# Local attention: the value projection issued after the value products instead of between the turned queries and keys

## The chip, the cores and the metric

The kernel runs on one core of one Trainium2 chip. The metric is device time in microseconds (us) of one execution, the median of the runs shown. The core's engines work in parallel and each runs its own instructions in order: TensorE (PE; PEld is its weight load), VectorE (DVE), ScalarE (ACT), GpSimd (POOL), and SyncE (SP), which issues DMAs here. They wait for each other on semaphores, written in the code as `wait_ge`.

## The reference, cut to what matters

The program is four levels of a small mixed network in float32, width 128, over 8 x 256 tokens as the kernel tiles them. Two of its eight parts are stacks of local attention layers, each followed by a gated feed-forward block: 2 layers with 8 heads and windows of 64 tokens (level 1), and 6 layers with 16 heads and windows of 32 tokens (level 2). One such attention layer is, for level 2:

```python
qkv = shift_tokens(x) @ Wqkv
q, k, v = jnp.split(qkv, 3, -1)                    # to 16 heads of 64
q = l2norm(q) * qs;  k = l2norm(k) * ksc           # then rotated (cos, sin, scale)
bk2, bv2 = (look(bk), look(bv))                    # this window and the one before it
sim = jnp.einsum('bhwie,bhwje->bhwij', bq, bk2) * QK_SCALE
attn = jax.nn.softmax(jnp.where(mask, -jnp.finfo(sim.dtype).max, sim), -1)
out = jnp.einsum('bhwij,bhwje->bhwie', attn, bv2)
x = out.reshape(b, n, INNER) @ Wo + x
```

## The kernel before, in words

`local_stack` (line 2572) loops over the layers of a level, at run time. In each it runs `local_attention` (L1215) and then the feed-forward block. All that the change touches is in `local_attention`, in the program of TensorE (`tensor`).

A **unit** is 128 tokens of one batch and 8 heads: N is 16 units in a layer of level 1 and 32 in a layer of level 2. The work is a software pipeline, written out by hand: in step s, TensorE projects the queries, keys and values of unit s, turns (transposes) the queries and keys of unit s-3 and computes their scores (TL = 3), turns the probabilities of unit s-5 and multiplies them with the values (XL = 5), and turns the output of unit s-6 (OL = 6). In every second step from s = 8 on it also projects the outputs of two units back to width 128 (`project_out`, L1358).

Level 2 is called **narrow** here (window 32, and `narrow` is true), level 1 **wide**. In a step of each, TensorE issues in this order before the change:

- narrow: query projection (L1280), `project_out` in every second step, turned probabilities (L1301), key projection (L1280), turned queries (L1287), **value projection (L1280)**, turned keys (L1294), the mask written to the score banks (L1309), value products `weigh` (L1341), scores (L1319), turned output (L1351);
- wide: query projection, `project_out`, first half of the probabilities, key projection, second half of the probabilities (L1301 twice), **value projection**, turned queries, mask, turned keys, value products, scores, turned output.

A float32 projection is one line in the program and two matmul records of 512 columns in the trace; the 32 value products and 32 scores of a narrow unit are 64 records each, each with a weight load.

Everything that is turned goes through one bank of PSUM, TURN. `bank_free` makes each turn wait until ScalarE has copied the one before it out of that bank. The copies are L1448 (probabilities, with the exponential), L1455 (queries), L1463 (keys) and L1488 (output); L1442 squares a projection and L1472 (wide) or L1477 (narrow, four instructions) keeps the projected values. The value projection and `project_out` share the bank V. ScalarE's own order in a step is: square of the queries, exponentials, square of the keys (wide: then the second exponentials), turned queries, turned keys, kept values, turned output. Only waits and this order tie ScalarE to TensorE.

Of the kernel before, what the change touches and what calls it, by code (L numbers as in the profile page):

```python
# [45 lines left out]
class Stage:  # L46
# [20 lines left out]
    def sem(self, name):  # L67
        if name not in self.sems:
            self.sems[name] = self.ctx.enter_context(self.nc.semaphore(f"{self.tag}_{name}"))
        return self.sems[name]  # L70
# [16 lines left out]
def cols(i, width, size=None):  # L87

    return bass.ds(i * width, size or width)
# [1125 lines left out]
def local_attention(core, st, heads, window, wqkv, wo, tab, mask):  # L1215
# [9 lines left out]
    sem = st.sem  # L1225
# [3 lines left out]
    Q, K, V, TURN, SCORES, OUT = 0, 1, 2, 3, 4, 6  # L1229
# [28 lines left out]
    TL, XL, OL = 3, 5, 6  # L1258
# [11 lines left out]
    def tensor(pe):  # L1270
# [7 lines left out]
        def project(u, kind, bank, name):  # L1278
            b, g, t = units[u]
            pe.matmul(psum[:, bank, :], hT[:, b % 2, cols(t, P)], wqkv[:, cols(kind * G + g, BANK)],  # L1280
                      start=True, stop=True).then_inc(sem(name), 1)

        def turn_q(u):
            pe.wait_ge(sem("q_unit"), u + 1)
            bank_free("q", u)
            for j in range(4):
                mm = pe.transpose(psum[:, TURN, cols(j, P)], qn[:, 0, u % 2, cols(j, P)], ident[:, :])  # L1287
            mm.then_inc(sem("q_turned"), 1)

        def turn_k(u):  # L1290
            pe.wait_ge(sem("k_unit"), u + 1)
            bank_free("k", u)
            for j in range(4):
                mm = pe.transpose(psum[:, TURN, cols(j, P)], qn[:, 1, u % 2, cols(j, P)], ident[:, :])  # L1294
            mm.then_inc(sem("k_turned"), 1)

        def turn_probs(u, i):
            pe.wait_ge(sem("centred"), u + 1)
            bank_free(("probs", "probs2")[i], u)
            for j in range(4):  # L1300
                mm = pe.transpose(psum[:, TURN, cols(j, P)], sp[:, u % 2, cols(4 * i + j, P)], ident[:, :])  # L1301
            mm.then_inc(sem("probs_turned"), 1)

        def open_scores(u):
            b, g, t = units[u]
            if u >= 1:
                pe.wait_ge(sem("centred"), u)
            for e in range(2):
                pe.matmul(psum[:, SCORES + e, 0:4 * KW], ident16[:, :], over(band[:, t, :], [0, 4], [1, KW]),  # L1309
                          start=True, stop=False, skip_group_check=True)  # L1310

        def scores(u):
            b, g, t = units[u]
            pe.wait_ge(sem("kT"), u + 1)
            for j in range(4):
                for w in range(NW):
                    for e in range(2):
                        rows = slice(DH * e, DH * e + DH)
                        mm = pe.matmul(psum[W * w:W * w + W, SCORES + e, cols(j, KW)],  # L1319
                                       qT[rows, u % 2, j, cols(w, W)],  # L1320
                                       kT[rows, (u // 2) % 2, j, t * P + W * w:t * P + W * w + KW],
                                       start=False, stop=True, skip_group_check=True)
            mm.then_inc(sem("scores"), 1)

        def weigh(u):
            b, g, t = units[u]
            r = u % RING
            pe.wait_ge(sem("probs"), FLIPS * (u + 1))
            pe.wait_ge(sem(f"vb{r}"), moves(t) * 16 * (u // RING + 1))
            if u >= 1:  # L1330
                pe.wait_ge(sem("o"), u)
            for j in range(4):
                for w in range(NW):
                    for e in range(2):
                        src = va if w % 2 == 1 else vb
                        at = (2 * j + e) * (DH + 1)
                        rows, key = slice(0, P), (2 * j + e) * P
                        if narrow:
                            at = ((w // 2) * 4 + j) * (DH + 1)
                            rows, key = slice(DH * e, DH * e + DH), j * P  # L1340
                        mm = pe.matmul(psum[W * w:W * w + W, OUT + e, cols(j, DH + 1)],  # L1341
                                       prT[rows, u % 2, key + W * w:key + W * w + W],
                                       src[rows, r, at:at + DH + 1],
                                       start=True, stop=True, skip_group_check=True)
            mm.then_inc(sem("weighed"), 1)

        def turn_out(u):
            pe.wait_ge(sem("o"), u + 1)
            bank_free("out", u)
            for j in range(4):  # L1350
                mm = pe.transpose(psum[:, TURN, cols(j, P)], o[:, u % 2, cols(j, P)], ident[:, :])  # L1351
            mm.then_inc(sem("o_turned"), 1)

        def project_out(j):
            g = units[2 * j][1]
            pe.wait_ge(sem("oT"), 2 * j + 2)
            for i in range(4):
                mm = pe.matmul(psum[:, V, 0:LEN], wo[:, 4 * g + i, :], oT[:, j % 2, i, :],  # L1358
                               start=(i == 0), stop=(i == 3))
            mm.then_inc(sem("out"), 1)  # L1360

        for s in range(N + OL + 1):
            new, turned, old, done = s < N, 0 <= s - TL < N, 0 <= s - XL < N, 0 <= s - OL < N
            if new:
                b = units[s][0]
                if b == 0:
                    pe.wait_ge(sem("first_shifted"), 2)
                else:
                    pe.wait_ge(sem("shifted"), 2 * b)
                if s >= 1:  # L1370
                    pe.wait_ge(sem("q_rotated"), s)
                project(s, 0, Q, "q")
            if s > OL and (s - OL) % 2 == 0:
                pe.wait_ge(sem("v"), min(s, N))
                if s - OL >= 4:
                    pe.wait_ge(sem("added"), (s - OL) // 2 - 1)
                project_out((s - OL) // 2 - 1)
            if old:
                turn_probs(s - XL, 0)
            if new:  # L1380
                if s >= 1:
                    pe.wait_ge(sem("k_rotated"), s)
                project(s, 1, K, "k")
            if old and not narrow:
                turn_probs(s - XL, 1)
            if turned and narrow:
                turn_q(s - TL)
            if new:
                if s >= 1:
                    pe.wait_ge(sem("v"), s)  # L1390
                if s - OL >= 2:
                    pe.wait_ge(sem("added"), (s - OL) // 2)
                project(s, 2, V, "v_in")
            if turned:
                if narrow:
                    turn_k(s - TL)
                    open_scores(s - TL)
                else:
                    turn_q(s - TL)
                    open_scores(s - TL)  # L1400
                    turn_k(s - TL)
            if old:
                weigh(s - XL)
            if turned:
                scores(s - TL)
            if done:
                turn_out(s - OL)

    def moves(t):
        if narrow:  # L1410
            return 4
        return 2 if t == 1 else 1
# [248 lines left out]
    with st.block() as block:  # L1661
        block.tensor(tensor)
        block.vector(vector)
        block.gpsimd(gpsimd)
        block.scalar(scalar)
        block.sync(sync)
# [1009 lines left out]
```

## Time and profile before

| | us |
|---|---|
| median of 3 runs | 3948.66 (3946.6 to 3957.44) |
| the profiled execution | 3946.9 |
| its span | 3945.1 |
| TensorE busy | 3382.6 (86% of the span) |
| VectorE busy | 2243.5 (57%) |
| ScalarE busy | 1747.0 (44%) |
| GpSimd busy | 1563.6 (40%) |
| the six narrow attention layers | about 250 each, from 1250.7 to 3238 with their feed-forward blocks between |
| the two wide attention layers | about 125 each, from 559 and 789 |

The span is what the profiler saw between the first and the last instruction. Busy shares are means over stages with different limits, so they tell which engine to look at, not what a change is worth. That is read from the stretch where the changed line runs: which instruction stood idle there, and what ended its wait. The chain of waits that ended last holds less than 1% of this span, so the stage itself has to be read through its timeline.

### The profile page before, as it was taken

How to read it: one execution, taken by the hardware profiler on the slowest of the kernel's cores; microseconds unless marked ns; L12 is line 12 of the kernel's file. 1: busy time of each engine (PE TensorE's matmuls, PEld its weight loads, DVE VectorE, ACT ScalarE, POOL GpSimd, SP SyncE). 2: the span in 40 equal slices, each digit the busy share in tenths (PEclk: the TensorE clock that was granted, in tenths of full speed). 3: DMA queues.
4: the chain of work that ended last, by engine and by line, in shares of the span. 5: the costliest groups of instructions: out<-in, count | busy, mean ns of one | idle time of the engine just before them, and what ended most of it. 6: DMA issues, size and time to landing. Idle time of an engine off the chain costs nothing. (4 is left out here: it accounts for less than half of the span.)

```text
span 3945.1 us, 101870 instructions
## 1 busy us (share of the span) xinstructions
PE 3382.6 (86%) x41304; PEld 1962.6 (50%) x41304; DVE 2243.5 (57%) x3852; ACT 1747.0 (44%) x3405; POOL 1563.6 (40%) x2608
## 2 busy tenths in 40 slices
PE   6999779798897998798799879878987988899798
PEld 3444646455453555455355545535553554445444
DVE  4333447375344774675477467647746764666533
ACT  2222325353244664564366456536644653455322
POOL 0000437072002772675187267618725770233200
PEclk7999889999798999998899999989989999999899
DMA  1111001010001110111111111111111110677422
GB/s 52 59 50 33 2 28 25 19 25 21 1 1 39 32 31 33 34 31 24 38 33 31 34 34 30 26 37 34 31 34 29 31 29 24 222 241 248 145 74 69
DMA packets 114599, 198.91 MB, mean 50 GB/s; under 512 B 20081, under 2 KB 77745, under 8 KB 110897
## 3 DMA queue, kind: packets, MB, share of 16 engines
q1 hardware_dynamic: 111184, 190.53, 16.1%
q8 instruction: 340, 5.57, 0.6%
q10 hardware_dynamic: 2928, 1.61, 0.1%
q14 instruction: 147, 1.20, 0.1%
HBM read 89.44 MB, written 51.51 MB: 36 GB/s over the span
## 5 line engine op out<-in xcount | busy, mean ns | idle before, releaser
L1280 PE MATMUL psum<-s_wqkv,s_hT 128*128 128x512 f32 x1344 | 718.7, 625 | 103.4 <-DVE s_hT L1570 88.7
L1523 POOL TENSOR_TENSOR s_cs<-s_cs,s_sn 128x512 f32<-128x512 f32 x448 | 568.8, 1272 | 319.7 <-DVE s_sn L1598 313.6
L1551 POOL TENSOR_TENSOR s_qn<-s_cs,s_rn 128x512 f32<-128x512 f32 x448 | 457.8, 1044 | 6.3 <-PE psum L1287 4.1
L1319 PE MATMUL psum<-s_kT,s_qT 64*32 64x64 f32 (+1 forms) x13312 | 230.9, 232 | 134.5 <-issue 126.6
L1593 DVE TENSOR_TENSOR s_cs<-psum,s_tab 128x512 f32<-128x512 f32 x448 | 306.5, 684 | 58.0 <-issue 31.7
L1442 ACT ACTIVATE s_sq<-psum 128x512 f32<-128x512 f32 x448 | 267.5, 597 | 161.7 <-PE psum L1280 160.1
L1611 DVE TENSOR_REDUCE s_mx<-psum 128x8 f32<-128x512 f32 (+1 forms) x224 | 171.9, 767 | 258.3 <-PE psum L1319 258.3
L1280 PEld LDWEIGHTS psum<-s_wqkv,s_hT 128*128 128x128 f32 x1344 | 216.6, 199 | 185.5 <-DVE s_hT L1570 95.6
L1598 DVE TENSOR_TENSOR s_sn<-psum,s_tab 128x512 f32<-128x512 f32 x448 | 305.0, 681 | 0.0
L1603 DVE TENSOR_REDUCE s_ss<-s_sq 128x8 f32<-128x512 f32 x448 | 302.8, 676 | 0.0
L273 POOL MEMSET s_ones<- 128x128 f32 x13 | 2.7, 204 | 745.9 <-POOLq L84 745.9
L1477 ACT ACTIVATE s_va<-psum 64x256 f32<-64x256 f32 x768 | 288.8, 376 | 14.8 <-PE psum L1280 8.1
L579 DVE TENSOR_TENSOR s_hid<-s_sg,psum 128x512 f32<-128x512 f32 x168 | 115.6, 688 | 284.6 <-PE psum L530 284.6
L1488 ACT ACTIVATE s_oT<-psum 128x512 f32<-128x512 f32 x224 | 133.9, 598 | 292.7 <-PE psum L1351 292.7
L1319 PEld LDWEIGHTS psum<-s_kT,s_qT 64*32 64x32 f32 (+1 forms) x13312 | 179.4, 108 | 154.7 <-issue 140.0
L1358 PE MATMUL psum<-s_oT,s_wo 128*128 128x256 f32 x896 | 229.6, 401 | 24.9 <-ACT s_oT L1488 24.9
L553 ACT ACTIVATE s_sg<-psum 128x512 f32<-128x512 f32 x168 | 100.3, 597 | 333.1 <-PE psum L525 333.1
L1448 ACT ACTIVATE s_prT<-psum 128x512 f32<-128x512 f32 x256 | 152.2, 595 | 205.0 <-PE psum L1301 204.6
L1518 POOL MEMSET s_kT<- 128x256 f32 (+1 forms) x8 | 2.9, 364 | 593.9 <-POOLq L84 593.9
L1358 PEld LDWEIGHTS psum<-s_oT,s_wo 128*128 128x128 f32 x896 | 167.5, 197 | 109.9 <-issue 90.3
L1463 ACT ACTIVATE s_kT<-psum 128x512 f32<-128x512 f32 x224 | 134.1, 599 | 189.9 <-PE psum L1294 189.9
L2369 POOL TENSOR_TENSOR s_sp<-s_sp,s_mx 128x1024 f32<-128x1024 f32 x64 | 121.1, 1893 | 230.0 <-DVE s_mx L2408 230.0
(379 smaller groups left out, 7001.7 us busy)
## 6 DMA issues: line engine op xcount, KB each, us to landing
rel_d<-s_raw SPq DMA_DIRECT2D x64, 768.0 KB, 4.2
s_vb<-s_va SPq DMA_DIRECT2D x576, 65.0 KB, 2.0
s_rel<-rel_d SPq DMA_DIRECT2D x64, 512.0 KB, 5.3
s_cb<-comb_d SPq DMA_DIRECT2D x18, 1024.0 KB, 6.4
s_wqkv<-in_l_wqkv SPq DMA_DIRECT2D x7, 1536.0 KB, 6.5
s_vb<-s_va SPq DMA_DIRECT2D x48, 130.0 KB, 2.3
s_vb<-s_va SPq DMA_DIRECT2D x192, 32.5 KB, 1.8
s_wo<-in_l_wo SPq DMA_DIRECT2D x7, 512.0 KB, 6.9
```

Of the source, the lines that this page charges most:

```text
L1280: pe.matmul(psum[:, bank, :], hT[:, b % 2, cols(t, P)], wqkv[:, cols(kind * G + g, BANK)], start=True, stop=True).then_inc(sem(name), 1)
L1319: mm = pe.matmul(psum[W * w:W * w + W, SCORES + e, cols(j, KW)], qT[rows, u % 2, j, cols(w, W)], kT[rows, (u // 2) % 2, j, t * P + W * w:t ...
L1358: mm = pe.matmul(psum[:, V, 0:LEN], wo[:, 4 * g + i, :], oT[:, j % 2, i, :], start=(i == 0), stop=(i == 3))
L1442: act.activation(sq[:, kind, :], psum[:, (Q, K)[kind], :], ACT.Square).then_inc(sem(name), 1)
L1448: act.activation(prT[:, u % 2, cols(i, BANK)], psum[:, TURN, :], ACT.Exp, scale=8.0).then_inc(sem("probs"), 1)
L1477: last = act.activation(va[DH * e:DH * e + DH, r, :].rearrange("p (c j d) -> p c j d", c=2, j=4)[:, c, :, 0:DH], psum[DH * c:DH * c + DH, ...
L1523: pool.tensor_tensor(cs[:, kind, u % 3, :], cs[:, kind, u % 3, :], sn[:, kind, u % 2, :], ALU.add).then_inc(sem(name), 1)
L1551: pool.tensor_tensor(qn[:, kind, u % 2, :].rearrange("p (h d) -> p h d", h=8), cs[:, kind, u % 3, :].rearrange("p (h d) -> p h d", h=8), o ...
L1593: dve.tensor_tensor(cs[:, kind, u % 3, :].rearrange("p (h d) -> p h d", h=8), x, over(tab[:, t, 2 * kind, :], [0, 8], [1, DH]), ALU.mult)
L1598: dve.tensor_tensor(y.rearrange("p h (f d) -> p h f d", f=2), swapped, over(tab[:, t, 2 * kind + 1, :], [0, 8], [hd, 2], [1, hd]), ALU.mul ...
L1603: dve.tensor_reduce(ss[:, (u // 2) % 2, u % 2, 8 * kind:8 * kind + 8], sq[:, kind, :].rearrange("p (h d) -> p h d", h=8), AX.X, ALU.add).t ...
L1611: dve.tensor_reduce(mx[:, u % 2, :].rearrange("p (j e) -> p j e", e=2), bank_scores(), AX.X, ALU.max).then_inc(sem("max"), 1)
```

## The change

Each step's value projection, with its two waits, is issued at another place in TensorE's program. Nothing is added or removed, and the programs of the other engines are the same.

```diff
@@ -1385,12 +1385,6 @@
             if turned and narrow:
                 turn_q(s - TL)
-            if new:
-                if s >= 1:
-                    pe.wait_ge(sem("v"), s)
-                if s - OL >= 2:
-                    pe.wait_ge(sem("added"), (s - OL) // 2)
-                project(s, 2, V, "v_in")
             if turned:
                 if narrow:
                     turn_k(s - TL)
@@ -1401,6 +1395,12 @@
             if old:
                 weigh(s - XL)
+            if new:
+                if s >= 1:
+                    pe.wait_ge(sem("v"), s)
+                if s - OL >= 2:
+                    pe.wait_ge(sem("added"), (s - OL) // 2)
+                project(s, 2, V, "v_in")
             if turned:
                 scores(s - TL)
```

On TensorE, in a narrow step without `project_out`, from the turned probabilities to the mask, before:

```order
L1301 MATMUL psum<-c_ident,s_sp 128x128 x4
L1280 MATMUL psum<-s_wqkv,s_hT 128x512
L1287 MATMUL psum<-c_ident,s_qn 128x128 x4
L1280 MATMUL psum<-s_wqkv,s_hT 128x512
L1294 MATMUL psum<-c_ident,s_qn 128x128 x4
L1309 MATMUL psum<-s_band,s_ident 128x256 x2
```

and the same stretch after:

```order
L1301 MATMUL psum<-c_ident,s_sp 128x128 x4
L1280 MATMUL psum<-s_wqkv,s_hT 128x512
L1287 MATMUL psum<-c_ident,s_qn 128x128 x4
L1294 MATMUL psum<-c_ident,s_qn 128x128 x4
L1309 MATMUL psum<-s_band,s_ident 128x256 x2
```

The second L1280, the value projection, no longer stands between the turned queries (L1287) and the turned keys (L1294).

On TensorE, in a wide step, the two places at which its order differs (s_sp: the centred scores that become probabilities; s_vb and s_va: the values), as a difference:

```order
 L1280 MATMUL psum<-s_wqkv,s_hT 128x512
 L1301 MATMUL psum<-c_ident,s_sp 128x128 x4
-L1280 MATMUL psum<-s_wqkv,s_hT 128x512
 L1287 MATMUL psum<-c_ident,s_qn 128x128 x4
 L1309 MATMUL psum<-s_band,s_ident 128x512 x2
```

```order
 L1341 MATMUL psum<-s_vb,s_prT 64x65 x2
 L1341 MATMUL psum<-s_va,s_prT 64x65 x2
+L1280 MATMUL psum<-s_wqkv,s_hT 128x512
 L1319 MATMUL psum<-s_kT,s_qT 64x128 x16
 L1280 MATMUL psum<-s_wqkv,s_hT 128x512
```

There the value projection left the place between the second turned probabilities and the turned queries. In both forms it now stands between the last value product (L1341) and the first score (L1319).

## Rows read from the trace of the kernel before

**Rows 1.** The page's first part: busy us, share of the span, instructions of each engine.

```profile
PE 3382.6 (86%) x41304; PEld 1962.6 (50%) x41304; DVE 2243.5 (57%) x3852; ACT 1747.0 (44%) x3405; POOL 1563.6 (40%) x2608
```

**Rows 2.** Busy time by stretch: one wide attention layer, then one narrow one.

```profile
core 0: us, PE busy (x) PEld busy (x) DVE busy (x) ACT busy (x) POOL busy (x), PEclk, DMA share, GB/s
559.20:681.60 122.40, 112.27 (x1076) 66.97 (x1076) 96.40 (x147) 63.55 (x117) 87.04 (x154) 0.99 0.11 25
1946.30:2190.20 243.90, 218.44 (x4236) 134.25 (x4236) 181.67 (x321) 148.86 (x312) 185.90 (x331) 0.98 0.13 32
```

**Rows 3.** TensorE's waits in that narrow layer: total us, times, longest.

```profile
PE psum L1319 <- issue: 18.6, 13, 1.8
PE psum L1280 <- DVE s_hT L1570: 9.8, 1, 9.8
PE psum L1287 <- POOL s_qn L1551: 4.1, 2, 3.4
PE psum L1280 <- DVE s_sn L1598: 1.8, 4, 0.6
PE psum L1319 <- ACT s_kT L1463: 0.7, 2, 0.5
```

**Rows 4.** Timeline of TensorE, one narrow step: start, duration, line, [idle before].

```profile
2006.97 1.02 PE L1280 MATMUL psum<-s_wqkv,s_hT 128*128 128x512 f32 x2
2007.92 0.63 PE L1301 MATMUL psum<-c_ident,s_sp 128*128 128x128 f32 x4
2008.38 1.02 PE L1280 MATMUL psum<-s_wqkv,s_hT 128*128 128x512 f32 x2
2009.32 0.63 PE L1287 MATMUL psum<-c_ident,s_qn 128*128 128x128 f32 x4
2009.79 1.02 PE L1280 MATMUL psum<-s_wqkv,s_hT 128*128 128x512 f32 x2
2010.73 0.63 PE L1294 MATMUL psum<-c_ident,s_qn 128*128 128x128 f32 x4
2011.19 0.38 PE L1309 MATMUL psum<-s_band,s_ident 128*128 128x256 bf16 x2
2011.51 0.25 PE L1341 MATMUL psum<-s_vb,s_prT 64*32 64x65 f32 x2
...
2012.13 0.23 PE L1341 MATMUL psum<-s_va,s_prT 64*32 64x65 f32 x2
2012.17 0.83 PE L1319 MATMUL psum<-s_kT,s_qT 64*32 64x64 f32 x62
2012.92 0.66 PE L1351 MATMUL psum<-c_ident,s_o 128*128 128x128 f32 x4
2013.42 0.59 PE L1280 MATMUL psum<-s_wqkv,s_hT 128*128 128x512 f32 x1
```

**Rows 5.** Timeline of ScalarE in the same step.

```profile
2009.50 0.60 ACT L1442 ACTIVATE s_sq<-psum 128x512 f32<-128x512 f32 x1 [0.32 <-PE psum L1280]
2010.00 0.59 ACT L1455 ACTIVATE s_qT<-psum 128x512 f32<-128x512 f32 x1
2011.39 0.60 ACT L1463 ACTIVATE s_kT<-psum 128x512 f32<-128x512 f32 x1 [0.81 <-PE psum L1294]
2011.89 1.53 ACT L1477 ACTIVATE s_va<-psum 64x256 f32<-64x256 f32 x4
2013.62 0.60 ACT L1488 ACTIVATE s_oT<-psum 128x512 f32<-128x512 f32 x1 [0.19 <-PE psum L1351]
```

**Rows 6.** Timeline of TensorE in a wide step.

```profile
616.40 0.63 PE L1301 MATMUL psum<-c_ident,s_sp 128*128 128x128 f32 x4
616.87 1.02 PE L1280 MATMUL psum<-s_wqkv,s_hT 128*128 128x512 f32 x2
617.81 0.63 PE L1287 MATMUL psum<-c_ident,s_qn 128*128 128x128 f32 x4
619.21 0.63 PE L1294 MATMUL psum<-c_ident,s_qn 128*128 128x128 f32 x4 [0.35 <-ACT s_qT L1455]
```

**Rows 7.** Timeline of ScalarE in that wide step.

```profile
617.07 0.59 ACT L1448 ACTIVATE s_prT<-psum 128x512 f32<-128x512 f32 x1
618.47 0.60 ACT L1455 ACTIVATE s_qT<-psum 128x512 f32<-128x512 f32 x1 [0.81 <-PE psum L1287]
```

**Rows 8.** TensorE's waits at the scores, all six narrow layers (1250 to 3240 us).

```profile
PE psum L1319 <- issue: 124.8, 83, 1.9
```

**Rows 9.** Timeline of TensorE around one of these waits.

```profile
2020.39 0.69 PE L1319 MATMUL psum<-s_kT,s_qT 64*32 64x64 f32 x46
2022.43 0.35 PE L1319 MATMUL psum<-s_kT,s_qT 64*32 64x64 f32 x16 [1.35 <-issue]
```

**Rows 10.** DMA queue q8, packets and MB: whole page, 2120 to 2153, 2020.0 to 2021.3 us.

```profile
q8 instruction: 340, 5.57, 0.6%
...
q8 instruction: 5, 0.08, 1.1%
...
q8 instruction: 1, 0.02, 4.9%
```

**Rows 11.** Timeline of TensorE in an early narrow step, without value products.

```profile
1974.78 0.86 PE L1319 MATMUL psum<-s_kT,s_qT 64*32 64x64 f32 x64 [0.47 <-ACT s_kT L1463]
```

**Rows 12.** Busy time by stretch, one of six short stretches at half the clock.

```profile
2440.10:2443.50 3.40, 3.40 (x9) 2.05 (x7) 1.67 (x3) 2.02 (x4) 2.58 (x11) 0.50 0.25 54
```

**Rows 13.** Timeline of TensorE just before that stretch.

```profile
2439.09 0.42 PE L1319 MATMUL psum<-s_kT,s_qT 64*32 64x64 f32 x28 [1.77 <-issue]
```

## The prediction

> **What bounds the kernel now.** I read the page first: TensorE is busy for 86% of the span and no other engine for more than 57% [rows 1]. The change touches only the attention layers, so the next view is the busy time of one wide and one narrow layer: TensorE is busy for 112.3 of 122.4 us and for 218.4 of 243.9 us, VectorE for 96.4 and 181.7 [rows 2]. TensorE is the bound in both, and what it pays there it pays in full unless it stood idle. Where it stood idle in the narrow layer, the view of its waits tells: 11.7 us for the first inputs and a few starting waits, 4.1 us for the first turned queries, and 18.6 us in 13 waits at the scores, L1319, whose releaser is "issue", which is no engine [rows 3]. Nothing is listed for the turned keys. Then the timeline of one narrow step: from one query projection to the next there are 6.45 us (2006.97 to 2013.42), and each piece starts before the one ahead has drained [rows 4]. Here I count in distances between starts, not in durations: the value projection is shown with 1.02 us, but the next piece starts 0.94 us after it (2009.79 to 2010.73).
>
> **The place that the projection leaves (narrow).** With the projection gone, the turned keys come next, and they need the TURN bank, so they wait for ScalarE's copy of the turned queries. ScalarE starts that copy at 2010.00, right behind its square of the keys, and needs 0.59 us [rows 5]. What a release costs beyond the end of the copy shows in the wide step, where it ends a wait: the copy ends at 618.47 + 0.60 = 619.07, the turned keys start at 619.21, 0.14 us later [rows 6, 7]. So in the narrow step the keys can start at 2010.00 + 0.59 + 0.14 = 2010.73. They start at 2010.73 today [rows 4]. The projection filled a wait of exactly its own size: taking it away brings the keys forward by nothing and leaves TensorE standing where it worked. This is a stall that the profile of before cannot list, since it was filled.
>
> **The same in the wide step.** There the projection stood between the second turned probabilities and the turned queries. The exponentials run from 617.07 to 617.66, plus 0.14 is 617.80; the queries start at 617.81 today [rows 6, 7]. Again nothing is gained by leaving.
>
> **The place that it takes.** Between value products and scores no wait is left to fill in a full step: the scores follow the products without a gap, and the copy of the keys that they need ends at 2011.99, before they start [rows 4, 5]. So the whole projection is added. Its price there is bounded by two rows. From below, I take the 0.94 us and subtract some 0.1 us, because the 128 small matmuls that stand there (0.66 us for the products, 2011.51 to 2012.17) start faster at the beginning than later, and a pause lets the sequencer run ahead: 0.85. From above, a change between large and small tiles costs about 0.15 us twice (last score to turned output, and mask to first product, whose distances are 0.1 to 0.15 us above those inside a group): 1.08. I take 0.97, since both effects must be present. Full steps, in which a new projection, turned queries and value products all exist, are s = 5 to 31, 27 in a narrow layer and 11 in a wide one (s = 5 to 15).
>
> - narrow: 6 layers x 27 x 0.97 = **+157** (138 to 175)
> - wide: 2 x 11 x 0.94 = **+21**. The small tiles there are 32 and 32, so I leave out both corrections.
> - the two steps s = 3 and 4 of each of the 8 layers have no value products; today their scores wait for the turned keys' copy, 0.47 us in such a step [rows 11], which the projection now fills. 16 x about 0.4 = **+6**.
>
> **What the new place gives back.** The "issue" waits at the scores are 124.8 us in 83 cases over the six layers [rows 8]. In the example TensorE runs 46 score records, which end at 2021.08, stands for 1.35 us in the middle of the group and goes on at 2022.43 [rows 9]. No semaphore can do that between two scores of one unit. What moved meanwhile is one packet of the queue q8, between 2020.0 and 2021.3. That queue carried 340 packets in 5.57 MB, 16 KB each, against 41304 matmuls and as many loads, 243 instructions to a packet [rows 1, 10]: it is TensorE's instruction stream. The small matmuls with their loads are 256 instructions, a whole block, and pass in 1.41 us (2011.51 to 2012.92, rows 4), while a block that was asked for during the value products serves only 1.1 to 2.4 us later. Five packets came in the 33 us of four steps [rows 10], and some two of them fall so that it is felt: 13 waits of 1.4 us in the layer shown [rows 3], 83 of 1.5 us in all six, of which I count 78 as full and 5 as small. The projection now stands between the packet's start and the place where TensorE runs out, so its time passes while the block is under way. Each full wait, being longer than the projection, becomes shorter by its whole price: 6 x 13 x 0.97 = 76, and the small ones give 3: **-79** (-60 if the block is asked for later when TensorE pauses, -140 if all of them go, with the 0.2 us of restart each).
>
> The Trainium skill's page "Runtime: NRT & Kernel Launch", section on the mechanics of the instruction fetch, states that blocks of 16 KiB, 256 instructions, are fetched by the engine's own queue while the current one executes, and that this is mostly hidden. The size agrees with the rows, the hiding does not (124.8 us). Were the fetch really hidden, these waits would have another cause, and the second rival below would hold.
>
> **ScalarE behind it.** The four copies of the values (1.53 us, rows 5) can now start only after the projection, 1.1 us after its start as a square starts 1.1 us after its projection (2008.38 to 2009.50). They then hold up the copy of the turned output, 0.60 us, and with it the next step's turned probabilities: 1.1 + 1.5 + 0.6 + 0.14 = 3.4 us from the projection's start. TensorE's own way there is 0.97 (projection) + 0.75 (scores) + 0.49 (output) + 0.95 (query projection) = 3.2. Steps with `project_out` have time enough, steps with a felt block wait too; some 7 steps of a layer are left, 6 x 7 x 0.25 = **+10** (0 to 20). VectorE's order hangs on the scores' end and keeps its distances; SyncE moves the values only after the copies, five steps ahead of need.
>
> **The clock.** Six times in the narrow layers the granted clock is 0.50 for 3.4 us, the 1.2 GHz level; in the example TensorE had stood for 1.77 us just before [rows 12, 13]. Waits that long should go, and with them up to 1.5 us each: **-5** (0 to -9). Against it, a pause of about 0.7 us now stands in every step; I see no row in which one that short was followed by half the clock.
>
> **Sum**, against the profiled execution's own 3946.9 us: +157 + 21 + 6 - 79 + 10 - 5 = +110, 4057 us. The median of the runs shown is 1.8 us above the profiled execution, so 4058 us, 2.8% slower. With all terms at their ends this forecast alone reaches from 4030 to 4105.
>
> **Rivals.**
>
> 1. *All block waits vanish.* For it: a window with a projection inside it lasts nearly as long as a packet takes to serve, and a pause at the keys gives time too. Against it: 0.97 is less than 1.5. The time: 3946.9 + 157 + 21 + 6 + 16 - 140 - 9 = 3998, 4000 against the median. Chance 0.10.
> 2. *No block wait shrinks*: the request follows TensorE's progress so that it is asked for later by what the projection takes, or the waits have another cause. Then 3946.9 + 157 + 21 + 6 + 10 = 4141, 4143 against the median. Chance 0.10. This is also what the rule of the runtime page would come to.
> 3. *The other side, no slower than before.* The mechanism is the pace of the small matmuls: if the scores wait in the queue while the projection runs and then go at the pace of the first ones, the projection costs much less than 0.97, and with all block waits gone as well the change breaks even. With rival 1's savings of 149 and its other costs of 43 reduced to the 27 of the wide and the early steps, the point is (149 - 27) / 162 = 0.75 us a step. At 0.75 the time is about 3949. Chance 0.04; two ends would have to meet.
> 4. *The turned keys don't wait*, so that the move itself is free and only the block waits shrink: 3946.9 - 79 = 3868, 3870 against the median. It needs the release of a shared bank to be no wait, and the wide step shows it as one (0.35 us, rows 6). Chance 0.03.
>
> **How the numbers follow.** The forecast has 0.73. The range 3990 to 4105 takes in its own ends and rival 1, about 0.8 in all, and leaves out rivals 2 to 4. A measurement of this kernel can tell about 0.3%, 12 us, from no change. Faster by more than that: rival 4 and a part of rival 3, 0.04. Within it: most of rival 3, 0.03. Slower: 0.93.
>
> **What the profile after would show.** In a narrow step L1294 has an idle time of about 0.7 us, released by ScalarE's L1455, in all some 110 to 120 us in six layers; in a wide step L1287 has the same, released by L1448. The turned queries keep their distance of 1.41 us to the turned keys. The wait of L1319 on "issue" falls from 124.8 to about 45 us, its cases to 78 or so of 0.5 to 0.9 us. L1301 shows small waits on L1488. A narrow step without a block wait lasts 7.4 to 7.6 us instead of 6.45. The forecast is wrong if the turned keys start less than 1.3 us after the turned queries (the filled wait was not there), if the waits on "issue" stay at their length or vanish (rivals 2 and 1), or if new ones appear at other lines.

## The result and the profile after

| | us |
|---|---|
| before, median of 4 runs | 3947.63 (3935.11 to 3957.44) |
| after, median of 4 runs | 4075.57 (4066.96 to 4084.66) |
| ratio | 1.0331, 95% interval 1.0297 to 1.0365 |
| the profiled execution after | 4078.14, span 4076.4 |

The kernel became 3.3% slower, 128 us, where 2.8% were forecast (4058 us, range 3990 to 4105).

First the page of after: the engines' busy time, and the two groups at which the change is seen, the turned keys and the scores.

```profile
PE 3459.1 (85%) x41304; PEld 1970.6 (48%) x41304; DVE 2244.6 (55%) x3852; ACT 1771.2 (43%) x3405; POOL 1565.1 (38%) x2608
...
L1294 PE MATMUL psum<-c_ident,s_qn 128*128 128x128 f32 x896 | 145.6, 287 | 160.6 <-ACT s_qT L1455 160.6
...
L1319 PE MATMUL psum<-s_kT,s_qT 64*32 64x64 f32 (+1 forms) x13312 | 223.4, 232 | 30.4 <-issue 30.4
```

TensorE did the same 41304 matmuls. The turned keys now have 160.6 us of idle time ahead of them, released by ScalarE's copy of the turned queries, and the scores only 30.4 us on "issue".

Now the busy time by stretch. Rows 2 end each layer at the start of its last projection record. In the kernel after, that record stands behind the last turned keys, mask and products, so stretches that end there don't hold the same work before and after. Here a **whole layer** reaches from its first projection to the end of its last `project_out` (285 to 296 us for a narrow layer before, not about 250), and its **full steps** from the turned queries of step 5 to those of the step behind the last full one (27 steps in a narrow layer, 11 in a wide one). The six whole narrow layers, before (1250.7 to 3281.1 us, without the blocks between) and after (1269.3 to 3402.4), as sums:

```profile
sum 1743.40, PE 1505.34 PEld 952.36 DVE 1174.13 ACT 971.56 POOL 1186.09; mean PE 250.89 PEld 158.73 DVE 195.69 ACT 161.93 POOL 197.68
...
sum 1840.30, PE 1562.37 PEld 954.91 DVE 1175.10 ACT 993.03 POOL 1187.52; mean PE 260.39 PEld 159.15 DVE 195.85 ACT 165.50 POOL 197.92
```

The full steps of the second narrow layer and their sum over the six, before and then after:

```profile
1627.60:1852.30 224.70, 202.56 (x4200) 129.94 (x4201) 162.34 (x283) 133.09 (x278) 172.59 (x308) 0.98 0.13 31
sum 1344.10, PE 1206.69 PEld 774.20 DVE 973.99 ACT 798.29 POOL 1028.82; mean PE 201.12 PEld 129.03 DVE 162.33 ACT 133.05 POOL 171.47
...
1665.40:1906.00 240.60, 211.16 (x4201) 129.82 (x4201) 161.84 (x283) 137.05 (x278) 169.79 (x306) 1.00 0.12 30
sum 1441.60, PE 1266.76 PEld 778.80 DVE 970.97 ACT 822.26 POOL 1020.57; mean PE 211.13 PEld 129.80 DVE 161.83 ACT 137.04 POOL 170.09
```

The two whole wide layers, before and after:

```profile
sum 350.30, PE 301.25 PEld 190.97 DVE 231.08 ACT 158.60 POOL 197.96; mean PE 150.63 PEld 95.48 DVE 115.54 ACT 79.30 POOL 98.98
...
sum 372.70, PE 307.83 PEld 191.03 DVE 230.71 ACT 161.27 POOL 198.12; mean PE 153.92 PEld 95.51 DVE 115.35 ACT 80.64 POOL 99.06
```

So the narrow layers cost 97 us more, which is what their full steps cost more, and the wide layers 22 us. What lies outside the attention layers took 1851 us before and 1863 after. These three add up to the 131 us between the two profiles. In all nine profiles of this study the part outside takes 1851 to 1867 us, and before has the shortest. Its mean granted clock there is 0.916, and 0.902 to 0.910 in the other eight, which would account for about that much. Why the clock differs there was not settled.

TensorE's waits in the narrow layer, after (rows 3):

```profile
PE psum L1294 <- ACT s_qT L1455: 22.8, 29, 0.9
PE psum L1280 <- DVE s_hT L1570: 10.8, 1, 10.8
PE psum L1319 <- issue: 4.1, 11, 0.7
```

and the timeline of TensorE in one narrow step without a block wait (rows 4):

```profile
2062.11 1.02 PE L1280 MATMUL psum<-s_wqkv,s_hT 128*128 128x512 f32 x2
2063.25 0.63 PE L1301 MATMUL psum<-c_ident,s_sp 128*128 128x128 f32 x4
2063.71 1.02 PE L1280 MATMUL psum<-s_wqkv,s_hT 128*128 128x512 f32 x2
2064.66 0.63 PE L1287 MATMUL psum<-c_ident,s_qn 128*128 128x128 f32 x4
2066.06 0.63 PE L1294 MATMUL psum<-c_ident,s_qn 128*128 128x128 f32 x4 [0.78 <-ACT s_qT L1455]
2066.53 0.38 PE L1309 MATMUL psum<-s_band,s_ident 128*128 128x256 bf16 x2
...
2067.63 1.12 PE L1280 MATMUL psum<-s_wqkv,s_hT 128*128 128x512 f32 x2
2068.69 0.86 PE L1319 MATMUL psum<-s_kT,s_qT 64*32 64x64 f32 x64
2069.48 0.66 PE L1351 MATMUL psum<-c_ident,s_o 128*128 128x128 f32 x4
2069.97 1.02 PE L1280 MATMUL psum<-s_wqkv,s_hT 128*128 128x512 f32 x2
```

A wait of 22.8 us stands where before none was listed, and the wait on issue fell from 18.6 to 4.1. The step takes 7.86 us (2062.11 to 2069.97) instead of 6.45. From turned queries to turned keys it is 1.40 us, as before (1.41, rows 4), although a projection of 0.94 us is gone from between them. From the first value product, 0.31 us behind the mask, to the turned output it is 2.64 us (2066.84 to 2069.48) instead of 1.41: the projection costs 1.22 us at its new place. And the turned probabilities follow the query projection after 1.14 us instead of 0.95; this is ScalarE's doing, whose timeline, after, shows it (rows 5):

```profile
2066.73 0.60 ACT L1463 ACTIVATE s_kT<-psum 128x512 f32<-128x512 f32 x1 [0.81 <-PE psum L1294]
2068.80 1.55 ACT L1477 ACTIVATE s_va<-psum 64x256 f32<-64x256 f32 x4 [1.47 <-PE psum L1280]
2070.37 0.60 ACT L1488 ACTIVATE s_oT<-psum 128x512 f32<-128x512 f32 x1
```

```profile
2071.11 1.10 PE L1358 MATMUL psum<-s_oT,s_wo 128*128 128x256 f32 x4
```

ScalarE stands for 1.47 us until the projection is there, copies the values until 2070.35, then the output until 2070.97; the next piece of TensorE, here `project_out`, starts 0.14 us later at 2071.11. By its own order it would have started at 2069.97 + 0.94 = 2070.91. In the full steps of the narrow layers this distance is 1.14 us in 72 cases and 0.94 to 0.96 us in the other 84, behind both kinds of next piece. The 0.2 us is too short a gap in busy time to be listed as a wait.

The wide step, TensorE, after (rows 6):

```profile
630.55 0.63 PE L1301 MATMUL psum<-c_ident,s_sp 128*128 128x128 f32 x4
631.96 0.63 PE L1287 MATMUL psum<-c_ident,s_qn 128*128 128x128 f32 x4 [0.78 <-ACT s_prT L1448]
...
635.06 1.12 PE L1280 MATMUL psum<-s_wqkv,s_hT 128*128 128x512 f32 x2
636.12 1.10 PE L1319 MATMUL psum<-s_kT,s_qT 64*64 64x128 f32 x32
```

Again 1.41 us from one turn to the next, now with the wait in sight, and 1.06 us from the projection at its new place to the scores.

### The profile page after: what moved, and what is told of

The parts are those of the page before. It is cut to its first block and busy times, and to the rows that moved or that the text cites. A ratio compares the mean times of both kernels' runs of the same rounds, so it can differ in the third digit from the quotient of the medians.

```text
span 4076.4 us, 101870 instructions
## 1 busy us (share of the span) xinstructions
PE 3459.1 (85%) x41304; PEld 1970.6 (48%) x41304; DVE 2244.6 (55%) x3852; ACT 1771.2 (43%) x3405; POOL 1565.1 (38%) x2608
## 5 line engine op out<-in xcount | busy, mean ns | idle before, releaser
L1280 PE MATMUL psum<-s_wqkv,s_hT 128*128 128x512 f32 x1344 | 731.6, 633 | 107.6 <-DVE s_hT L1570 90.5
L1280 PEld LDWEIGHTS psum<-s_wqkv,s_hT 128*128 128x128 f32 x1344 | 213.9, 197 | 203.0 <-DVE s_hT L1570 97.5
L1294 PE MATMUL psum<-c_ident,s_qn 128*128 128x128 f32 x896 | 145.6, 287 | 160.6 <-ACT s_qT L1455 160.6
L1319 PEld LDWEIGHTS psum<-s_kT,s_qT 64*32 64x32 f32 (+1 forms) x13312 | 171.1, 109 | 201.8 <-issue 192.1
L1319 PE MATMUL psum<-s_kT,s_qT 64*32 64x64 f32 (+1 forms) x13312 | 223.4, 232 | 30.4 <-issue 30.4
```

## The experiments

Seven kernels were run, each a small edit of the kernel before. Each was profiled once. From these profiles, the six narrow layers of each, in us; the last column is TensorE's time in waits on "issue" there, at whatever line:

| kernel | whole layers | full steps | waits on "issue" |
|---|---|---|---|
| before | 1743 | 1344 | 128 |
| after | 1840 | 1442 | 30 |
| narrow_only | 1840 | 1442 | 31 |
| wide_only | 1737 | 1349 | 126 |
| small_projection | 1728 | 1342 | 123 |
| extra_projection | 1837 | 1419 | 36 |
| small_extra | 1770 | 1350 | 80 |
| output_in_cut | 1705 | 1318 | 77 |
| products_in_gap | 1639 | 1244 | 9 |

Two of the expectations below start from 124 us for the narrow and 30 us for the wide layers. These came from stretches that end at the last projection; whole layers give 97 and 22.

### The two kinds of layers apart

The move in narrow layers alone, narrow_only, is

```diff
-            if new:
+            if new and not narrow:
...
             if old:
                 weigh(s - XL)
+            if new and narrow:
+                if s >= 1:
+                    pe.wait_ge(sem("v"), s)
+                if s - OL >= 2:
+                    pe.wait_ge(sem("added"), (s - OL) // 2)
+                project(s, 2, V, "v_in")
```

and wide_only has `narrow` and `not narrow` exchanged.

> The value projection moved in the six narrow layers alone; the two wide layers are as before. In the traces of before and after the six narrow attention stretches together grew by 124 us and the two wide ones by 30. If both moves cost what they show and nothing else differs: before + 95 to 125 us, so 4043 to 4072 us, with the distance from turned queries to turned keys still 1.41 us in a narrow step. If part of the loss came from a tie between the levels or was chance of the one profile: outside of this.

Measured: ratio 1.0276 (1.0238 to 1.0314), 4051.46 us, +110 us. The narrow layers took 96 us more, as good as the 97 with both moves made.

> The value projection moved in the two wide layers alone. The traces show these two stretches 30 us longer with both moves made; the narrow move alone measured 1.0276 and both 1.0331, which leaves 0.0055 or 22 us. Theory (the emptied wait at the turned queries gives nothing back, the new place costs 1.2 us in 22 full steps): before + 20 to 32 us, turned queries still 1.41 us behind the second turned probabilities. Rival (the wide layers lose nothing of their own): within 10 us of before.

Measured: ratio 1.0066 (1.0044 to 1.0087), +26 us by the ratio and +32 between the medians, at the upper bound of the theory. The two wide layers took 25 us more. TensorE's wait at the turned queries in its wide layers:

```profile
PE psum L1287 <- ACT s_prT L1454: 20.9, 26, 1.1
```

The two parts add up, 2.8% and 0.7% against 3.3% for both, and the wide layers pay for the move without having block waits to win back.

### Taking the work from the old place

```diff
-                project(s, 2, V, "v_in")
+                if narrow and turned and old:
+                    g = units[s][1]
+                    pe.matmul(psum[:, V, 0:64], hT[:, units[s][0] % 2, cols(units[s][2], P)],
+                              wqkv[:, (2 * G + g) * BANK:(2 * G + g) * BANK + 64],
+                              start=True, stop=True).then_inc(sem("v_in"), 1)
+                else:
+                    project(s, 2, V, "v_in")
```

> The order of before, but in full narrow steps the value projection has 64 columns instead of 512 (it leaves out seven eighths of the values, so the output is not the reference's). It takes most of the work away from the old place and adds none anywhere. Theory (the projection fills ScalarE's wait exactly): the turned keys still start 1.41 us after the turned queries, they now show an idle time of about 0.7 us released by L1455, and the total stays within 12 us of before although some 160 x 0.8 = 130 us of matmul time are gone. Rival (the old place has a price of its own): about 100 to 130 us faster, near 3830.

Measured: ratio 1.0003 (0.9985 to 1.0022). The timeline of TensorE in a narrow step (L1395 is the small projection):

```profile
2012.88 0.63 PE L1287 MATMUL psum<-c_ident,s_qn 128*128 128x128 f32 x4
2013.34 0.33 PE L1395 MATMUL psum<-s_wqkv,s_hT 128*128 128x64 f32 x2
2014.29 0.63 PE L1294 MATMUL psum<-c_ident,s_qn 128*128 128x128 f32 x4 [0.61 <-ACT s_qT L1461]
```

In the full steps of the narrow layers TensorE's busy time fell by 96 us (1110.7 against 1206.7), and their time stayed within 2 us (1341.9 against 1344.1). The turned keys start 1.41 us after the turned queries, as ever. This is the clearest sign of a filled wait: work that fills one can be taken away for nothing. The rival is out.

### Adding work at the new place alone

```diff
             if old:
                 weigh(s - XL)
+            if new and turned and old and narrow:
+                g = units[s][1]
+                for e in range(2):
+                    pe.matmul(psum[:, SCORES + e, LEN:2 * LEN], hT[:, units[s][0] % 2, cols(units[s][2], P)],
+                              wqkv[:, (2 * G + g) * BANK + LEN * e:(2 * G + g) * BANK + LEN * e + LEN],
+                              start=True, stop=True)
```

> The order of before with its value projection where it was, plus a second projection of the same size (2 x 256 columns, into the unused halves of the score banks, its result never read) between value products and scores in full narrow steps. It adds at the new place without taking anything from the old one. Theory (leaving the old place gives nothing back, the whole price is that of the new place, 1.2 us a step less the shortened block waits): the same as the narrow move alone, 4035 to 4070, at most some 20 us less since ScalarE need not wait for this projection; L1319's waits on issue fall from 125 us to 20 to 50. Rival (the new place is cheap and the loss lies in the emptied old place): within 30 us of before.

Measured: ratio 1.0284 (1.0252 to 1.0315), 4054.38 us, beside 4051.46 for the narrow move in the same series. So the theory stands and the rival is out: the price is that of the new place. The waits on "issue" fell from 128 to 36 us, within the 20 to 50 expected. The whole narrow layers took 94 us more, nearly as much as in the real move (96), but not in the same steps. In the full steps it is +75 against +98 us. In these steps the real move has 14 us for ScalarE's late values and 6 us more in block waits; with this kernel's extra projection no values are copied, and the next piece follows the query projection by 0.94 us in every step (below, 2042.84 to 2043.78). In the steps behind the full ones, where nothing is projected any more, this kernel loses about 19 us: 10 us are block waits, which the kernel before does not have there, and the granted clock is 0.86 instead of 0.90. (The extra matmuls go, with `start=True`, into the banks where the mask already waits for the scores, and the scores came out changed. They are not read otherwise.)

```profile
2039.39 0.38 PE L1309 MATMUL psum<-s_band,s_ident 128*128 128x256 bf16 x2
2040.50 1.13 PE L1407 MATMUL psum<-s_wqkv,s_hT 128*128 128x256 f32 x4
2041.56 0.86 PE L1319 MATMUL psum<-s_kT,s_qT 64*32 64x64 f32 x64
2042.35 0.66 PE L1351 MATMUL psum<-c_ident,s_o 128*128 128x128 f32 x4
...
2042.84 1.02 PE L1280 MATMUL psum<-s_wqkv,s_hT 128*128 128x512 f32 x2
2043.78 1.97 PE L1358 MATMUL psum<-s_oT,s_wo 128*128 128x256 f32 x8
```

### What the cut itself costs

```diff
             if old:
                 weigh(s - XL)
+            if new and turned and old and narrow:
+                g = units[s][1]
+                pe.matmul(psum[:, SCORES, LEN:LEN + 64], hT[:, units[s][0] % 2, cols(units[s][2], P)],
+                          wqkv[:, (2 * G + g) * BANK:(2 * G + g) * BANK + 64],
+                          start=False, stop=True, skip_group_check=True)
```

> The order of before plus a small extra matmul (64 columns, into the unused half of a score bank, never read) between value products and scores in full narrow steps. It measures what cutting the group of small matmuls costs by itself. In the traces the full projection costs 1.22 us there, of which its two passes are 0.87; theory: the remaining 0.36 us is paid for any cut, so this one costs 0.36 + 0.11 = 0.47 us a step (+76), and each of the 78 full block waits gets shorter by the same 0.47 (-37): before + 30 to 45 us, the waits on issue at the scores near 85 us. Rival (the price goes with the columns, 1.22 / 8 = 0.15 a step): before + 5 to 15 us.

Measured: ratio 1.0115 (1.0090 to 1.0140), +45 us by the ratio and +51 between the medians, at or just above the upper end of the theory's. The narrow layers took 27 us more. TensorE's timeline (L1406 is the small matmul), and its waits on "issue" in the six layers:

```profile
2005.65 0.38 PE L1309 MATMUL psum<-s_band,s_ident 128*128 128x256 bf16 x2
2006.76 0.43 PE L1406 MATMUL psum<-s_wqkv,s_hT 128*128 128x64 f32 x2
2007.12 0.34 PE L1319 MATMUL psum<-s_kT,s_qT 64*32 64x64 f32 x14
```

```profile
PE psum L1319 <- issue: 72.6, 64, 2.1
...
PE psum L1351 <- issue: 4.3, 6, 0.9
PE psum L1280 <- issue: 3.0, 6, 0.8
```

From mask to this matmul it is 1.11 us and on to the scores 0.36. Less the 0.31 from mask to first product, and with 0.79 from scores to output as in the trace of after, the group takes 0.80 + 0.36 + 0.79 = 1.95 us instead of 1.41: 0.54 for a matmul whose two passes need about 0.1. So the cut costs about 0.4 us by itself, which a price by columns (0.15 us) can't give. The block waits fell by 48 us (127.8 to 79.9), a little more than the 78 x 0.54 = 42 of the theory. At the scores alone it is 54 us; 7 us of that moved to the turned output and the next projection. With 162 x 0.54 = +87 against -48, and some -10 for the clock, +29 is expected in the narrow layers, and +27 is there. The profiled execution is 37 us above that of before; its other 10 us lie outside the attention layers (1862 against 1851 us), at a lower granted clock (0.904 against 0.916).

### Cutting with work that exists anyway

```diff
             if old:
                 weigh(s - XL)
+            if done:
+                turn_out(s - OL)
             if turned:
                 scores(s - TL)
-            if done:
-                turn_out(s - OL)
```

> The order of before with the turned output (L1351) moved from behind the scores to between value products and scores, in both kinds of layers: work that exists anyway cuts the group, and the value projection stays in its gap. Theory: one more pair of changes of tile size, 0.36 us in 156 full narrow steps (+56) and 20 wide ones (+7), against block waits shorter by 0.46 + 0.36 = 0.8 us each (78 x 0.8 = 64) and fewer stretches of half the clock (-5): before - 20 to + 10 us. Rival (the block waits shrink only by what the new work takes beyond the old order, 0.36): before + 30 us.

Measured: ratio 0.9914 (0.9889 to 0.9938), -28 us between the medians and -34 by the ratio, a little better than the theory's best. The waits at the scores fell from 126.6 to 76.4 us:

```profile
PE psum L1319 <- issue: 76.4, 84, 1.3
```

The mechanism works, but many waits stay, up to 1.3 us long, and each step pays for the cut. From the first value product to the next query projection it is 2.17 us instead of 1.90, 162 x 0.27 = +43 us. Against it stand -50 us of waits, and the clock: it was granted in full throughout the full steps, where before it was not (see the clock below). The full steps took 27 us less, the whole narrow layers 38 us less, the wide layers 4 us less; the part outside took 16 us more in this profile (clock 0.903).

### Filling the wait and cutting the group

```diff
             if turned and narrow:
                 turn_q(s - TL)
-            if new:
+            if old and narrow:
+                weigh(s - XL)
+            if new and not narrow:
...
+                project(s, 2, V, "v_in")
+            if turned and narrow:
+                turn_k(s - TL)
+            if new and narrow:
...
             if turned:
                 if narrow:
-                    turn_k(s - TL)
                     open_scores(s - TL)
...
-            if old:
+            if old and not narrow:
                 weigh(s - XL)
```

> Narrow layers only: the value products go between turned queries and turned keys, and the value projection between turned keys and mask, so that useful work fills ScalarE's wait and the burst of small matmuls is still cut in two, by 1.7 us of large ones. Theory: the wait at the turned keys stays filled (products 0.65 us plus two changes of tile size), the waits on issue nearly vanish (-125 us), against one more pair of changes between tile sizes, 0.15 to 0.35 us a step (+25 to +55): 3850 to 3885 us. Rival (the block waits only move to another line when the burst is cut): 3965 to 4000.

Measured: ratio 0.9776 (0.9748 to 0.9804), 3852.19 us, 2.2% faster than before and 5.5% faster than after. The narrow layers took 105 us less. Its narrow step, and its waits at the scores:

```profile
2006.01 0.63 PE L1287 MATMUL psum<-c_ident,s_qn 128*128 128x128 f32 x4
2006.56 0.25 PE L1341 MATMUL psum<-s_vb,s_prT 64*32 64x65 f32 x2
...
2007.41 0.63 PE L1294 MATMUL psum<-c_ident,s_qn 128*128 128x128 f32 x4
2007.88 1.02 PE L1280 MATMUL psum<-s_wqkv,s_hT 128*128 128x512 f32 x2
2008.74 0.38 PE L1309 MATMUL psum<-s_band,s_ident 128*128 128x256 bf16 x2
2009.05 0.86 PE L1319 MATMUL psum<-s_kT,s_qT 64*32 64x64 f32 x64
2009.84 0.66 PE L1351 MATMUL psum<-c_ident,s_o 128*128 128x128 f32 x4
```

```profile
PE psum L1319 <- issue: 8.6, 27, 0.6
```

The same 1.40 us between queries and keys are filled by the 64 records of the value products, and the value projection stands in the cut, earlier by one piece than in the change under study, where ScalarE has its values in time. From turned queries to turned output it is 3.83 us instead of 3.60 (rows 4), 0.23 us longer by the cut, and the block waits are all but gone (128 to 9 us, at all lines together). The rival, waits that only move, is out.

## Why the prediction was right, and where its sizes were off

The direction, the mechanism and the range held; the sizes of several terms were off, and the price at the new place is the step that failed: it lies above the prediction's own upper bound. That the total came within 18 us of the forecast is in part luck, as the misses have different signs.

- **The emptied wait** (step "the place that the projection leaves"): right to the hundredth. Forecast was no change of 1.41 us between the turns, 1.40 to 1.41 were measured in narrow and wide steps, and small_projection shows that the work there was free. The forecast idle time of 110 to 120 us in six layers came out as 150.9 us over the whole layers. Of it 14.0 us were there before, in the last steps of a layer, which have no projection; 0.78 us in each full step make 126, where I had said 0.7, and the steps s = 3 and 4 the rest.
- **The price at the new place**: 0.97 us was forecast with an upper bound of 1.08, 1.22 was measured. I had let two changes of tile size (+0.15 us each) be offset by a quicker start of the second group of small matmuls. That offset is not there: the scores take 0.79 us to the turned output, which is half of the old group of 1.41 us and one more change, so the pause before them made them no quicker (without a cut they take 0.76 us). And the first pass of the projection itself is longer behind small tiles, 1.12 us for the pair instead of 1.02. The 0.25 us too little made 162 x 0.25 = 41 us. In the wide step the distance from projection to scores is 1.06 instead of 0.94, and a plain wide step grew from 8.38 to 9.45 us, 22 x 1.07 = 24 us instead of 21. The whole wide layers show 22.
- **The block waits**: -79 forecast, 127.8 to 30.4 measured, -97, and about 3 us of restarting with it. The wait became shorter by the projection's price, as the step said; since the price was 1.22, more was given back, and of waits of 1.5 us about 0.4 is left. So the second miss offsets about half of the first: 21 against 41.
- **ScalarE behind it**: +10 forecast, 72 x 0.20 = 14 found. The size held, the reason was wrong in one part. The step said that steps with `project_out` have time enough. They don't: `project_out` waits for the turned output's copy as well (its `wait_ge` on `oT`), and its start at 2071.11, 0.14 us after that copy, shows it. Half of the 72 cases are such steps.
- **The clock**: -5 forecast, 0 to -9. The step counted the six short stretches of half the clock, and these are all gone. It missed two long ones of 20.5 us, each right behind a block wait of 1.75 us in the last full step of the second and of the fifth narrow layer. The same wait in the third layer (1.74 us, TensorE goes on at 2194.3) was followed by none, so the wait alone doesn't settle it. This is the first of the two, before:

```profile
1846.20:1866.70 20.50, 15.87 (x297) 11.90 (x297) 4.20 (x9) 4.78 (x8) 6.76 (x15) 0.50 0.04 9
```

  After, the granted clock is 1.00 in all full steps, where it was 0.98 to 1.00 before, and 0.95 instead of 0.90 in the steps behind them. That is about -15 us in the full steps and -6 behind them. The pauses of 0.78 us in each step brought no stretch of half the clock.

Added up for the full steps of the narrow layers: 162 x 1.22 = +198, ScalarE +14, block waits -97, their restarts -3, clock about -15: +97, where the profiles show +97.5. With +6 for the steps 3 and 4, -6 behind the full steps, +22 for the wide layers and +12 outside the attention layers that is 131, the difference of the two profiles; the medians have 128. The 12 us outside are no part of the change's mechanism, and the prediction had none.

Rival 1 (all block waits vanish) is refuted, a quarter is left. Rival 2 (none shrinks) is refuted: the waits got shorter by about what was put between, in after and in four of the experiments. That they are waits for instructions rests on the queue: in each of the 83 waits of over 0.3 us before, and in the 46 of after, a packet of q8 starts ahead of the stop, and TensorE goes on 2.2 to 3.0 us after that start, while the queue has only 340 packets in 3945 us. The rule of the Trainium skill ("Runtime: NRT & Kernel Launch", instruction fetch mechanics), that the fetch of blocks is mostly hidden, does not hold for this group of small matmuls: 128 us of waits before, 30 after. Rival 3 needed a price of 0.75 us and met 1.22. Rival 4 is refuted by the wait at L1294 itself.

## What to carry to other kernels

A place in an in-order program can hide a wait that no view lists, since work fills it. Before moving work away, add up what the next instruction waits for (copy start, duration, release) and compare it with when it starts now; if the two agree, the move saves nothing there, and its whole price is paid at the new place, less what it takes off waits that stand there. Then look for other ready work to leave in the gap: here the value products fit it, and turned a loss of 3.3% into a gain of 2.2%. And let the stretches that you compare end at an instruction that the change leaves in its place.

## What the runs showed of the hardware

- TensorE stops inside a group of small matmuls, in waits of about 1.5 us, 128 us over six layers, and goes on 2.2 to 3.0 us after a 16 KB packet on its instruction queue has started. Other work between that start and the place where it stops shortens the waits by about its own time (to 80 us with a cut of 0.54 us, to 30 with 1.22, and to 9 with the products moved away).
- One large matmul within a group of small-tile ones costs 0.3 to 0.4 us besides its own passes: 0.54 us for one of 64 columns, whose passes need about 0.1, and 1.22 for one of 512, which takes 0.94 among large ones.
- Behind two block waits of 1.75 us the granted clock was 0.50 for 20.5 us; behind a third of the same length it was not.
- In extra_projection, matmuls with `start=True` into the unused halves of the score banks changed the scores that were accumulating in the other halves; in small_extra, a matmul with `start=False` into one such half did not. The two also differ in the number of columns and banks, and no closer test was made.
